# Intermediate and quantized form share pages by group, half the slots of two groups quantized in down units, three part buffers

### What is the reference?

```python
def _mx_linear(x, w):
    return jnp.einsum('bsh,oh->bso', _q_act(x), _q_w(w))    # blocks of 32 along the contracted axis
gate = _mx_linear(x, w_gate)          # x [8192, 2048], w_gate, w_up [8192, 2048]
up = _mx_linear(x, w_up)
inter = jax.nn.silu(gate) * up
ffn = _mx_linear(inter, w_down)       # w_down [2048, 8192]
x = _layernorm(x + ffn)
```

### What was edited?

`INTER` and `IQ` become one set of 48 pages of 128 x 512 float32. In even groups slot t lies in pages 2t and 2t+1 and its quantized form takes page 2t; in odd groups it lies in 2t+1 and 32+t, and its quantized form takes 32+t. So a slot of the next group never needs the page of a quantized form that is still to be multiplied, and slots of groups 1 and 2 can be quantized ahead of the gate/up units that follow: eight of them in the eight down units before, one each, the other eight in every second gate/up unit. Group 0 (in gate/up 1) and group 3 (in down 2) keep their places. The part buffers become three, with a tile of their own, where one of the two lay over the tile of the running maxima; the absolute values get a second buffer. The residual and the results of the last stage move to other tiles, and the buffer in which GpSimd's DMA descriptors are written is set to 4096.

```diff
 def part_buffer(e):
-    return (e // 2) % 2
+    return (e // 2) % 3

 def slots_to_quantize(u):
     kind, g, t = UNITS[u]
-    if kind == "gu" and g > 0:
-        return [(g - 1) * NC + t]
+    if kind == "gu" and g == 1:
+        return [t]
+    if kind == "gu" and g > 1 and t % 2 == 0:
+        return [(g - 1) * NC + NC // 2 + t // 2]
+    if kind == "dn" and g < NG - 2:
+        return [(g + 1) * NC + t]
     if kind == "dn" and g == NG - 2:
         return [(NG - 1) * NC + 2 * t, (NG - 1) * NC + 2 * t + 1]
...
-    nc = bass.Bass("TRN2", target_bir_lowering=False)
+    nc = bass.Bass("TRN2", target_bir_lowering=False, dynamic_dma_scratch_size=4096)
...
-        INTER = sb("INTER", [128, NC * T])
-        IQ = sb("IQ", [128, NC * T], BF16)
+        PAGES = sb("PAGES", [128, 3 * NC * HT])
+        INTER = PAGES[:, 0:2 * NC * HT]
+        IQ = PAGES[:, 2 * NC * HT:3 * NC * HT].bitcast(BF16)
...
+        PB = sb("PB", [128, 4 * HT])
+        IABS2 = sb("IABS2", [128, T], BF16)
...
+        page = lambda n: PAGES[:, n * HT:(n + 1) * HT]
+        places = lambda g, t: (2 * t, 2 * t + 1) if g % 2 == 0 else (2 * t + 1, 2 * NC + t)
+        ghalf = lambda g, t, hf: page(places(g, t)[hf])
+        qslot = lambda g, t: page(2 * t if g % 2 == 0 else 2 * NC + t).bitcast(BF16)
...
-        part = [YB[:], IM[:, 0:2 * T].bitcast(F32)]
+        part = [YB[:], PB[:, 0:2 * HT], PB[:, 2 * HT:4 * HT]]
...
                 def silu(n, hf):
                     h.wait_ge(gu_mm, 2 * n + hf + 1)
-                    if n >= NC:
+                    if n >= NC and hf == (n // NC + 1) % 2:
                         h.wait_ge(iq_y, n - NC + 1)
+                    elif n >= 2 * NC:
+                        h.wait_ge(dn_mm, 2 * NC * (n // NC - 1))
...
                 def down_copy(e):
                     h.wait_ge(dn_mm, e + 1)
-                    b, g = part_buffer(e), e // (2 * NC)
+                    b = part_buffer(e)
                     if part_uses(e, b) > 0:
                         h.wait_ge(d_acc[b], 16 * part_uses(e, b))
-                    if b == 1:
-                        h.wait_ge(i_run, (g + 2) * (NC - 1))
-                        h.wait_ge(i_inv, g + 2)
                     h.activation(ypart(e), psD(e)[:], Act.Copy, scale=Y_SCALE).then_inc(dn_cp, 1)
```

More of the change, by code:

```diff
@@ L105, in slots_to_quantize, with maxima_end @@
     return []
+def maxima_end(w):
+    return UNITS[w][1] if gu_index(w) is not None and UNITS[w][2] == NC - 1 else None
 def build_program():
-    nc = bass.Bass("TRN2", target_bir_lowering=False)
+    nc = bass.Bass("TRN2", target_bir_lowering=False, dynamic_dma_scratch_size=4096)
     xown = nc.dram_tensor("xown", [NC, 128, T], F32, kind="ExternalInput").ap()
@@ L159, in build_program @@
         islot = lambda t: INTER[:, t * T:(t + 1) * T]
+        page = lambda n: PAGES[:, n * HT:(n + 1) * HT]
+        places = lambda g, t: (2 * t, 2 * t + 1) if g % 2 == 0 else (2 * t + 1, 2 * NC + t)
+        gslot = lambda g, t: PAGES[:].rearrange("p (n m) -> p n m", m=HT)[:, places(g, t)[0]:places(g, t)[1] + 1:
+                                                                         places(g, t)[1] - places(g, t)[0]]
+        ghalf = lambda g, t, hf: page(places(g, t)[hf])
+        qslot = lambda g, t: page(2 * t if g % 2 == 0 else 2 * NC + t).bitcast(BF16)
+        halves = lambda ap: ap.rearrange("p (i m) -> p i m", m=HT)
         ihalf = lambda t, hf: INTER[:, t * T + hf * HT:t * T + (hf + 1) * HT]
@@ L212, in build_program @@
         turned = [words(a, 512) for a in (0, 512, 1024, 1536, 6656, 7168)]
-        yt = INTER[:].rearrange("p (j k m) -> p j k m", k=8, m=256)
+        ytx = XQ[:].bitcast(F32).rearrange("p (j q r m) -> p j q r m", q=4, r=2, m=256)
+        ytc = INTER.rearrange("p (j q i r m) -> p j q i r m", q=4, i=2, r=2, m=256)[:, :, :, 1]
+        yt = lambda j: ytx[:, j] if j < 4 else ytc[:, j - 4]
+        ytk = lambda j, k: yt(j)[:, k // 2, k % 2, :]
+        yt4 = lambda i, k: (ytx, ytc)[i][:, :, k // 2, k % 2, :]
         sums = YB[:, 512:640]
@@ L222, in build_program @@
         off = YB[:, 704:712]
-        yres = [words(2048 * k, 2048) for k in range(4)] + [WST[k // 2][:, (k % 2) * 2048:(k % 2 + 1) * 2048] for k in range(4)]
+        yres = [ABS[:].bitcast(F32), Y16[:].bitcast(F32), WQ[0][:, 0:4096].bitcast(F32), PB[:]] + [WST[k // 2][:, (k % 2) * 2048:(k % 2 + 1) * 2048] for k in range(4)]
         d_const = sem("d_const")
@@ L231, in build_program @@
         d_w = [[sem(f"d_w{s}{i}") for i in range(2)] for s in range(2)]
-        d_acc = [sem(f"d_acc{i}") for i in range(2)]
+        d_acc = [sem(f"d_acc{i}") for i in range(3)]
         d_rl = [sem(f"d_rl{j}") for j in range(NC // 2)]
@@ L352, in _ @@
                         e = (NG - 2) * NC * 2 + 4 * j
-                        h.wait_ge(iq_y, (NG - 1) * NC + 2 * j + 2)
+                        if j < 4:
+                            h.wait_ge(gu_mm, 2 * NC * NG)
+                        else:
+                            h.wait_ge(iq_y, (NG - 1) * NC + 4 * j - 12)
                         for k in (e, e + 2):
                             h.wait_ge(d_acc[part_buffer(k)], 16 * (part_uses(k, part_buffer(k)) + 1))
-                        h.dma_start(out=yt[:, j], in_=resd[j].rearrange("p k i m -> p k (i m)")).then_inc(d_rl[j], 16)
+                        h.dma_start(out=yt(j), in_=resd[j].rearrange("p (q r) i m -> p q r (i m)", r=2)).then_inc(d_rl[j], 16)
                 for n in range(16):
@@ L541, in _ @@
                     wq = WQ[v % 2]
-                    after_group = kind is not None and v > 0 and UNITS[v - 1][0] == "gu" and UNITS[v - 1][2] == NC - 1
+                    ended = maxima_end(v - 1)
                     h.wait_ge(w_q, v + 1)
@@ L555, in _ @@
                                     mm.then_inc(gu_mm, 1)
[L556 to L559, removed]
+                                if ended is not None and hf == 1 and c in (1, 8):
+                                    perm_inter(ended, c // 8)
                                 if hf == 1 and c == NC - 1 and v + 2 < NU:
@@ L563, in _ @@
                         e0 = dn_index(v)
-                        src = IQ if g < NG - 1 else XQ
                         w3 = pair3(wq[:])
@@ L574, in _ @@
                                 for c in range(NC):
-                                    mm = h.matmul(dst, src[:, c * T + k * 128:c * T + (k + 1) * 128], w3[:, :, c, :],
+                                    mm = h.matmul(dst, qslot(g, c)[:, k * 128:(k + 1) * 128], w3[:, :, c, :],
                                                   start=(c == 0), stop=(c == NC - 1))
[L577 to L580, removed]
+                                    if b == 2 and ended is not None and (q, c) in ((0, 4), (1, 8)):
+                                        perm_inter(ended, q)
                                 if b == 3 and q == 0 and v + 2 < NU:
@@ L606, in silu @@
                     h.wait_ge(gu_mm, 2 * n + hf + 1)
-                    if n >= NC:
+                    if n >= NC and hf == (n // NC + 1) % 2:
                         h.wait_ge(iq_y, n - NC + 1)
+                    elif n >= 2 * NC:
+                        h.wait_ge(dn_mm, 2 * NC * (n // NC - 1))
+                    elif n == NC:
+                        for i in range(6):
+                            h.wait_ge(d_turn[i], 16 * len(range(i, 2 * NC, 6)))
                     elif n == 0 and hf == 0:
                         h.wait_ge(xq_y, NC)
-                    h.activation(ihalf(n % NC, hf), psG(n, hf)[:], Act.Silu, scale=SILU_SCALE).then_inc(i_silu, 1)
+                    h.activation(ghalf(n // NC, n % NC, hf), psG(n, hf)[:], Act.Silu, scale=SILU_SCALE).then_inc(i_silu, 1)
                 def inter_abs(n):
@@ L621, in inter_abs @@
                             h.wait_ge(i_inv, g)
-                        if g >= 2:
-                            h.wait_ge(d_acc[1], 16 * part_uses((g - 1) * 2 * NC, 1))
                         dst = IRUN
                     else:
[L626 to L631, removed]
+                        if n >= 3:
+                            h.wait_ge(i_run, max(g * (NC - 1) + t - 2, g * (NC - 1)))
+                        dst = IABS if t % 2 else IABS2
+                    slot = gslot(g, t).bitcast(BF16).rearrange("p i (n two) -> p i n two", two=2)[:, :, :, 1]
+                    h.activation(halves(dst[:]), slot, Act.Abs).then_inc(i_abs, 1)
                 def down_copy(e):
                     h.wait_ge(dn_mm, e + 1)
-                    b, g = part_buffer(e), e // (2 * NC)
+                    b = part_buffer(e)
                     if part_uses(e, b) > 0:
                         h.wait_ge(d_acc[b], 16 * part_uses(e, b))
-                    if b == 1:
-                        h.wait_ge(i_run, (g + 2) * (NC - 1))
-                        h.wait_ge(i_inv, g + 2)
                     h.activation(ypart(e), psD(e)[:], Act.Copy, scale=Y_SCALE).then_inc(dn_cp, 1)
@@ L652, in y_square @@
```

(40 more changed lines are left out.)

### What does the profiler show before the change?

One profiled execution on the slowest core, in us unless ns is written; L12 is line 12 of the kernel. 1 busy time (PEld: TensorE's weight loads), 2 busy tenths in 40 slices (PEclk: granted clock), 3 DMA queues, 4 the chain that ended last, 5 costly groups with the idle time before them and its releaser, 6 DMA issues.

```text
span 1791.7 us, 26995 instructions; the slowest of 8 cores (1764.9 to 1791.7 us)
## 1 busy us (share of the span) xinstructions
PE 1531.1 (85%) x8909; PEld 906.8 (51%) x9004; DVE 1579.4 (88%) x2009; ACT 1349.7 (75%) x1110; POOL 50.5 (3%) x52
## 2 busy tenths in 40 slices
PE   3678668999989888898989988898998887978995
PEld 1444343444434434587634443787444344767884
DVE  3747898999999999967899999877999999988994
ACT  4714747999978888756898888767988887465764
POOL 0000000000000000001000000011000000110000
PEclk8688789999999999998999999999999999998997
DMA  9910362444433333588844333699533335899525
GB/s 299 313 54 4 78 154 94 141 141 143 160 121 136 126 134 125 153 173 181 198 142 141 132 127 129 170 207 202 164 140 123 123 132 157 194 227 234 178 94 188
DMA packets 61674, 274.78 MB, mean 153 GB/s; under 512 B 5984, under 2 KB 23136, under 8 KB 35424
## 3 DMA queue, kind: packets, MB, share of 16 engines
q1 hardware_dynamic: 54624, 247.88, 43.8%
q0 software_dynamic: 6912, 25.17, 9.3%
HBM read 231.08 MB, written 41.94 MB: 152 GB/s over the span
## 4 chain that ended last, share of the span: by engine, by line
issue 32%; DVE 26%; PE 17%; DMA 11%; ACT 10%; SPq 1%; DVEq 1%; ACTq 0%; another core or an unknown queue 0%; POOLq 0%
DMA WST<-wdA 7%; DVE WQ L888 6%; PE bank L575 6%; ACT ABS L591 4%; PE bank L550 4%; PE bank L552 3%; DVE ABS L825 3%; ACT WST L594 3%; DVE Y L867 3%; DVE INTER L962 2%; DMA WST<-wuA 2%; DVE ABS L830 2%; DVE IQ L957 2%; ACT Y L601 1%; DMA INTER<-xprev 1%
## 5 line engine op out<-in xcount | busy, mean ns | idle before, releaser
L550 PE MATMUL bank<-XQ,WQ 128*128 128x512 bf16 x1943 | 738.9, 380 | 68.5 <-DVE WQ L888 65.5
L552 PE MATMUL bank<-XQ,WQ 128*128 128x512 bf16 x1944 | 738.9, 380 | 6.5 <-DVE WQ L888 4.1
L594 ACT ACTIVATE WST<-WST 128x2048 bf16<-128x2048 uint16 x192 | 468.7, 2487 | 0.0
L867 DVE SCALAR_TENSOR_TENSOR Y<-WST,WINV 128x2048 f16<-128x2048 f32 x192 | 438.0, 2284 | 1.6
L591 ACT ACTIVATE ABS<-WST 128x2048 bf16<-128x2048 bf16 x192 | 358.7, 1905 | 68.6 <-DMA WST<-wdA 35.2
L575 PE MATMUL bank<-WQ,IQ 128*128 128x256 bf16 x3072 | 356.4, 279 | 21.4 <-DVE WQ L888 20.6
L550 PEld LDWEIGHTS bank<-XQ,WQ 128*128 128x128 bf16 x1984 | 194.4, 98 | 318.9 <-issue 93.0
L575 PEld LDWEIGHTS bank<-WQ,IQ 128*128 128x128 bf16 x3072 | 306.4, 100 | 67.6 <-issue 25.1
L552 PEld LDWEIGHTS bank<-XQ,WQ 128*128 128x128 bf16 x1984 | 194.3, 98 | 228.7 <-issue 2.8
L888 DVE TENSOR_TENSOR WQ<-Y,WEM 128x4096 bf16<-128x4096 f16 x96 | 219.6, 2287 | 3.6 <-DVE Y L880 2.0
L825 DVE TENSOR_TENSOR ABS<-ABS 128x2048 bf16<-128x2048 bf16 x96 | 116.9, 1218 | 68.8 <-ACT ABS L591 68.7
(11 more groups left out here) (145 smaller groups left out, 1218.8 us busy)
## 6 DMA issues: line engine op xcount, KB each, us to landing
WST<-wgA SPq DMA_DIRECT2D x64, 1024.0 KB, 6.1
WST<-wuA SPq DMA_DIRECT2D x64, 1024.0 KB, 6.2
WST<-wdA SPq DMA_DIRECT2D x64, 1024.0 KB, 6.2
resd<-YB POOLq DMA_DIRECT2D x24, 512.0 KB, 11.6
resd<-IM POOLq DMA_DIRECT2D x24, 512.0 KB, 11.3
INTER<-xprev SPq DMA_DIRECT2D x16, 512.0 KB, 13.4
INTER<-xown SPq DMA_DIRECT2D x16, 512.0 KB, 13.7
resd<-IQ SPq DMA_DIRECT2D x32, 256.0 KB, 5.2
```

Of the source, the lines that this page charges most:

```text
L550: h.matmul(psG(n, hf)[:], wq[:, c * 128:(c + 1) * 128], xs, start=(c == 0), stop=(c == NC - 1))
L552: mm = h.matmul(psU(n, hf)[:], wq[:, 2048 + c * 128:2048 + (c + 1) * 128], xs, start=(c == 0), stop=(c == NC - 1))
L594: h.activation(lobf(wtile(v, i)), lo16(wtile(v, i)), Act.Copy, scale=STICKY).then_inc(w_stk, 1)
L867: h.scalar_tensor_tensor(Y16[:, i * 2048:(i + 1) * 2048].rearrange("p (c m) -> p c m", m=128), wtile(v, i).rearrange("p (c m) -> p c m", m ...
```

### What were the times without the change?

| stretch of the span, us | stage | TensorE busy | VectorE busy | ScalarE busy |
|---|---|---|---|---|
| 740 to 880 | down 0 | 121.71 | 102.97 | 89.00 |
| 880 to 1128 | gate/up 2 | 223.00 | 245.44 | 221.59 |
| 1128 to 1250 | down 1 | 112.50 | 96.61 | 83.25 |
| 1250 to 1500 | gate/up 3 | 225.36 | 247.37 | 224.00 |
| 1500 to 1650 | down 2 | 121.29 | 138.13 | 88.01 |
| 1650 to 1770 | down 3 | 116.40 | 109.95 | 80.86 |

### What was expected?

VectorE was taken to bound the third and fourth gate/up stages. From 1791.7 us, 30 off for these stages, 4 added in the second down stage and 6 off for store waits gave about 1759 us, range 1738 to 1786.

### What happened to the run time?

Change in run time: -0.46%.

The changed kernel takes 1782.45 us against 1790.84 us (medians of 20 runs each), a ratio of 0.9954 with a 95% interval of 0.9937 to 0.9970: some 8 us faster, where 32 us were forecast. The profiled execution took 1779.2 us on its slowest core.

What follows compares the result with a forecast made beforehand.

Steps and rivals of the forecast that it cites:

- The bound: Third and fourth gate/up stages: VectorE, busy 245.44 of 248 us, sets the pace at 15.5 us per unit.
- The 2.58 us: Price of one quantized slot on VectorE, 1216 + 683 + 682 ns; eight taken out save 20.6 us per gate/up stage.
- lost smoothing: Third and fourth gate/up stages: slots only in every second unit, so about 14.3 us per unit was raised to 14.6.
- I take 14.6 us per unit: Third and fourth gate/up stages: pace after the change, saving 15 us per stage, 30 us for two.
- 4 us more for the slots: First two down stages take the slots into VectorE's idle 37 and 25 us: 4 us added in the second, nothing in the first.
- 6 us less from the third part buffer and the freed tile: Three accumulating down stages: ScalarE's waits for an accumulating store shrink, 6 us back in all.
- The strongest way to no gain: Down stages: slots delay weight loads, 2.58 us showing in each of 16 units, 41 us back, 1794 us in all.
- The tail: End of the kernel: it moves to other tiles and costs the same.

### Why the prediction missed

The main cause: in the two gate/up stages that were relieved of half their slots, VectorE could not carry the time won in a unit without a slot into the next unit with one, because it met an unready product first. (A unit is one step in which TensorE multiplies one set of weights while VectorE quantizes the next. In every second one, the heavy unit, VectorE also quantizes a slot, 128 features by 1024 tokens of the group before; the other is the light unit.) A pair of units took 30.18 us where its VectorE work is 29.2 us; two nearly even units took 29.31 us once the work was split over them. The two stages saved 7.2 and 6.6 us where 15 each were foreseen. That is some 16 of the 24 us by which the cores' mean fell short of the forecast; 4 us are in the down stages, 2.7 us from the last down stage to the end, and 1.5 us ahead of the down stages.

- **The bound was read rightly.** VectorE was said to set the pace of these stages, with one slot in each unit. With the slots put back into every unit, all else kept, the units took 15.61 us again, as in the kernel before.
- **A slot was priced too high, and an allowance made up for it by luck.** The 2.58 us are the sum of a slot's three records, but VectorE's records overlap: behind one of 2.28 us the next begins 2.20 us after its start. Two units with slots took 31.22 us and a pair with one slot holds 29.2 us of VectorE work, so a slot taken out was worth 2.0 us, some 16 us a stage and not 20.6; the overlap is part of that difference. The prediction came to 14.3 us per unit (its rows give 15.5 - 1.29 = 14.2) and added 0.3 us for lost smoothing. The 14.6 us that it took are half of these 29.2 us: all of it is VectorE's work, and nothing was left for a wait.
- **The step that failed is the pace after the change: "I take 14.6 us per unit", 15 us saved per stage.** What came is 15.09 us per unit in an undisturbed pair, and 7 us a stage. The step divided VectorE's remaining work by the number of units, with a small allowance. That holds only if VectorE may run ahead in the light unit. It may not: at the start of each unit's work its instruction order has the product of the unit that TensorE is just finishing. In the light unit VectorE is done early (13.67 us), then stands for 0.81 us or more until TensorE and ScalarE deliver, and only then begins the heavy unit's 15.7 us. Meanwhile TensorE, in its turn, waits some 2 us for the heavy unit's weights. From one such product to the next, VectorE's heavy unit up to its finished weights (15.1 us), TensorE's unit on these weights (some 14 us) and ScalarE's activation (0.6 us) run one behind the other, which with the hand-overs is the pair's 30.18 us; the light unit's gain lies beside them. Each engine gives away in one unit of the pair what it needs in the other.
- **That it is this wait is shown, not argued.** With only that product moved in VectorE's order, behind the slot's divide and clip, the pair fell to 29.55 us, the stages from 243 to 236 us and the kernel to 1757.1 us. With the slot's work split over both units the stages took 235.5 us each and the kernel 1756.03 us. These are 29.7 and 30.8 us less than the kernel before on the same chip, near the 32 us foreseen: the 15 us a stage were there (14.9 and 14.4 with the work split), and the order of instructions withheld half.
- The page "PSUM — Partial Sum Buffer" of the Trainium skill, section "Engine vs sequencer instructions", says that VectorE's and ScalarE's queues are strictly first in, first out. The trace agrees: for 0.81 us VectorE idled on the product while the slot's divide, two instructions behind it, did not start; put ahead of the product, the same divide began without a wait.
- **A second part was not in the prediction: TensorE's clock.** After some of its longer waits (2.18 us in one of them) the granted clock fell to half, 1.2 GHz, for some 3.5 us, and VectorE's next unit with a slot took 1.6 or 1.7 us more. Over the eight cores 15 units of the third gate/up stage were stretched like this, 1.9 for each core, so about 3 us a stage. The stage has seven such pairs beside its first two units; their 0.87 us make 6 us. The two together are 9 us, and the stage's first two units give back 0.9 us (28.6 us against 29.5 with the work split), which is close to the 7.7 us that splitting the slots won in that stage.
- **The clock part was not isolated.** In both repaired kernels it went away in that stage together with the long waits (longest 1.6 and 1.0 us), and no run held the waits and changed the clock alone. The pair's 30.18 us do not need it: a pair of the same core through which the clock stayed at 1.00 lasted 30.19 us.
- **The down stages were summed about rightly, from terms that were off.** Foreseen were 4 us more for the slots and 6 us less from the third part buffer and the freed tile, 2 us less in all. Measured over the three stages were 2.0 us more; with the same down stages and only the gate/up stages repaired it was 1.7 us less and 0.2 us more. By the run with the slots put back, the slots cost 6 to 8 us in the first two of these stages, and the rest of the change gains some 7 us there; what in the rest gains it was not taken apart. ScalarE's waits for an accumulating store, 15.2 us in the second down stage before, do not appear in it after.
- **The strongest way to no gain did not come.** It had each slot's full 2.58 us showing in each of 16 down units, 41 us in all; 6 to 8 us of that showed.
- **The tail was taken as free and costs about 2 us:** from the last multiplication of weights to the end, the cores needed 38.4 us on average before and 40.7 us after, and 40.0 to 40.4 us in the three experiments, which share the new tail.

### What carries over to other kernels?

When work is taken out of every second unit of a pipeline, the average of the two units is its new pace only if the bounding engine has nothing to wait for between them; look in its instruction order for the first operation that needs the other engine's latest result, and put independent work ahead of it. If the work can be cut into equal halves, spreading it evenly gives the same without relying on slack. The mark of it in the waits was a stage in which two engines are both short of full and wait for each other, each in its turn.

### What did the runs show of the hardware?

TensorE's granted clock fell to 0.50 after a wait of no more than 2.18 us between dense stretches at 1.00, and matmuls of 512 columns then came 0.43 us apart for about 3.5 us. In the kernel before, waits of up to 1.7 us in nearly every unit of the same stage brought no such fall (clock 1.00 on all eight cores). In the changed kernel waits of 2.18 us did not all bring one: of two on the slowest core, 30 us apart, the first left the clock at 1.00 and the second brought 0.50. There were 15 stretched units in the third gate/up stage of eight cores, of 64 with a slot.

The page "Advanced Engine Details and Errata" of the Trainium skill, section "Clock Domains", has the array's clock gated to 1.2 GHz when it is idle. The trace agrees as to the level, 0.50 of full speed after the wait.
